# Attention layer as features by tokens: VectorE's pair loop unrolled, two row transfers, two buffers for the group sums, GpSimd's normalising in pieces

**Profile.** One profiled execution on the slowest core, in us unless ns is written; L12 is line 12 of the kernel. 1 busy time (PEld: TensorE's weight loads), 2 busy tenths in 40 slices (PEclk: granted clock), 3 DMA queues, 4 the chain that ended last, 5 costly groups with the idle time before them and its releaser, 6 DMA issues.

```text
span 1763.3 us, 39540 instructions
## 1 busy us (share of the span) xinstructions
PE 1670.4 (95%) x14168; PEld 867.6 (49%) x14168; DVE 1519.8 (86%) x2565; ACT 1363.2 (77%) x2619; POOL 259.0 (15%) x405
## 2 busy tenths in 40 slices
PE   6899999999999999999999999999999999999996
PEld 5777777776444344434343343434343434343442
DVE  6667666768999899989899998989898989998991
ACT  4556655563898798979788887878897979897896
POOL 1122221220000101010110101010101010110102
PEclk9999999999999899999999999999998999999998
DMA  5555565552222323223232313232323223232313
GB/s 180 159 157 186 188 196 180 161 161 80 60 76 65 92 64 87 81 77 93 73 85 70 93 58 93 70 96 67 94 65 86 78 73 93 80 85 69 94 42 80
DMA packets 109970, 175.73 MB, mean 100 GB/s; under 512 B 25916, under 2 KB 54332, under 8 KB 109756
## 3 DMA queue, kind: packets, MB, share of 16 engines
q1 hardware_dynamic: 107356, 164.75, 32.1%
q0 software_dynamic: 2272, 8.26, 1.2%
q10 hardware_dynamic: 128, 0.13, 0.0%
HBM read 103.81 MB, written 67.95 MB: 97 GB/s over the span
## 4 chain that ended last, share of the span: by engine, by line
PE 50%; DVE 13%; issue 7%; DMA 2%; SPq 1%; DVEq 1%; ACT 0%; POOL 0%
PE ps_out L1183 22%; PE ps_scores L1164 15%; PE ps_maxima L187 13%; DVE max_halves L1110 12%; DMA q_stack<-max_lo 2%; SPq L174 1%; PE ps_maxima L1198 1%; DVEq L100 0%; ACT probs L1057 0%; POOL max_lo L1025 0%; DVE rec L1124 0%; DVE o_t_rec L1133 0%; DMA rec_by_row<-o_t_rec 0%; POOL max_hi L1023 0%; SPq L993 0%
## 5 line engine op out<-in xcount | busy, mean ns | idle before, releaser
L1110 DVE TENSOR_REDUCE max_halves<-ps_maxima 128x1 f32<-128x512 f32 x2000 | 1205.0, 678 | 69.5 <-PE ps_maxima L187 55.2
L1057 ACT ACTIVATE probs<-ps_scores 128x512 f32<-128x512 f32 x2048 | 1083.8, 599 | 181.8 <-PE ps_scores L1164 159.5
L1164 PE MATMUL ps_scores<-q_stack,k_stack 50*128 50x512 f32 x2048 | 742.2, 456 | 11.1 <-DMA q_stack<-max_lo 9.8
L187 PE MATMUL ps_maxima<-k_stack,q_stack 48*128 48x512 f32 x2000 | 715.1, 451 | 30.5 <-DVE max_halves L1110 29.1
L1183 PE MATMUL ps_out<-probs,v_tile 128*17 128x344 f32 (+3 forms) x8192 | 607.3, 392 | 0.0
L1164 PEld LDWEIGHTS ps_scores<-q_stack,k_stack 50*128 50x128 f32 x2048 | 336.7, 189 | 246.9 <-ACT probs L1057 175.1
L187 PEld LDWEIGHTS ps_maxima<-k_stack,q_stack 48*128 48x128 f32 x2000 | 330.6, 189 | 237.4 <-DVE max_halves L1110 209.1
L1183 PEld LDWEIGHTS ps_out<-probs,v_tile 128*17 128x17 f32 x8192 | 164.8, 97 | 258.9 <-issue 228.5
L631 DVE TENSOR_TENSOR hl<-hf,hh 128x512 fp32r<-128x512 f32 x128 | 133.8, 1060 | 64.7 <-ACT hh L472 64.7
L471 ACT ACTIVATE hf<-psA,b1c 128x512 f32<-128x512 f32 x128 | 88.4, 690 | 114.5 <-PE psA L711 114.5
L1010 POOL TENSOR_TENSOR max_above<-max_halves 128x16 f32<-128x16 f32 x63 | 13.8, 219 | 955.8 <-DVE max_halves L1110 955.8
(11 more groups left out here) (92 smaller groups left out, 936.0 us busy)
## 6 DMA issues: line engine op xcount, KB each, us to landing
qk_parts<-qk_st SPq DMA_DIRECT2D x128, 256.0 KB
q_stack<-qk_parts SPq DMA_DIRECT2D x128, 128.0 KB
k_stack<-qk_parts SPq DMA_DIRECT2D x128, 128.0 KB
o_by_pair<-o_t SPq DMA_DIRECT2D x63, 256.0 KB, 2.0
v_pairs<-v_st SPq DMA_DIRECT2D x16, 544.0 KB, 6.9
v_tile<-v_pairs SPq DMA_DIRECT2D x64, 136.0 KB
xin<-x SPq DMA_DIRECT2D x16, 512.0 KB, 5.4
xt_in<-x_t SPq DMA_DIRECT2D x16, 512.0 KB, 6.2
```

The lines of the kernel that those rows point to most:

```text
L187: return nc.tensor.matmul(bank, q_stack[rows, qt * P:(qt + 1) * P], k_stack[rows, kh * BANK:(kh + 1) * BANK], start=True, stop=True)
L1057: nc.scalar.activation(pr[:, t % NP, s, :], sc[:, score_bank(it, j, 4 * t + s), :], ACT.Exp, scale=1.0 / D ** 0.5).then_inc(probs_ready, 1)
L1110: nc.vector.tensor_reduce(mpart[:, j % 2, s:s + 1], mx[:, max_bank(j, n), :], AX_X, ALU.max).then_inc(maxima_taken, 1)
L1164: nc.tensor.matmul(sc[:, score_bank(it, j, s), :], ks[r][rows, kt * P:(kt + 1) * P], qs[r][rows, qh * BANK:(qh + 1) * BANK], start=True, s ...
```

**Timings so far.**

- median of 3 runs: 1762.05 us (1760.61 to 1763.78)
- the profiled execution: 1765.28 us, its span 1763.3 us
- TensorE matmul (PE) busy: 1670.4 us, 95% of the span
- VectorE (DVE) busy: 1519.8 us, 86%
- ScalarE (ACT) busy: 1363.2 us, 77%
- GpSimd (POOL) busy: 259.0 us, 15%
- mean granted TensorE clock: 0.972

**Reference program.**

```python
# x: 8 x 1024 x 256, 16 heads of 16; ternary FFN weights, d_ff = 1024
def attn(x, Wq, Wk, Wv):
    q, k, v = ((x @ W.T).reshape(B, S, H, Hd) for W in (Wq, Wk, Wv))
    energy = jnp.einsum('bqhd,bkhd->bhqk', q, k)
    attn = softmax(energy / jnp.sqrt(jnp.float32(256)), axis=-1)
    return jnp.einsum('bhqk,bkhd->bqhd', attn, v).reshape(B, S, D)

def ffn(x, W1, W2, b1, b2):
    h = relu(jnp.einsum('bsd,fd->bsf', x, quantize(W1)) + b1)
    return jnp.einsum('bsf,df->bsd', h, quantize(W2)) + b2

xn = layernorm(x)
out = x + attn(xn, ...) + ffn(xn, ...)
```

**Patch.**

- VectorE's loop over the groups of part B is written out, so it has no register values and no jump back.
- `place_rows` makes two transfers, each for both heads' rows, instead of four; the waits on it count accordingly.
- `numerators`, `rec_by_row` and their semaphore are doubled; a group's parts are loaded in two halves, during two pairs, and GpSimd adds a group one pair later.
- The last reciprocal is taken in two halves of the columns; SyncE issues the first half's row transfers and ScalarE the second's.
- In part A GpSimd's two normalising operations are each split into four pieces of 256 columns, and the rows are no longer broadcast over two halves.

```diff
--- before.py
+++ after.py
@@ -168,11 +168,9 @@
 
 def place_rows(eng, q_stack, mhi, mlo, done):
 
-    for a in range(2):
-        for n, part in enumerate((mhi, mlo)):
-            row = HALF * a + MROW + n
-            eng.dma_start(q_stack[row:row + 1, :].bitcast(F32),
-                          part[a * NT:(a + 1) * NT, :].bitcast(F32)).then_inc(done, 16)
+    for n, part in enumerate((mhi, mlo)):
+        row = MROW + n
+        eng.dma_start(q_stack[row:row + HALF + 1:HALF, :].bitcast(F32), part[:].bitcast(F32)).then_inc(done, 16)
 
 
 def joined(mpart, side):
@@ -408,18 +406,20 @@
 
             def norm_t(k):
 
-                def row(n):
-                    return rows[:, n, :].unsqueeze(1).broadcast_to([P, DH, BLK])
-
                 pool.wait_ge(rows_loaded, 16 * k)
                 pool.wait_ge(xt_loaded[k % 2], 16 * (k // 2 + 1))
                 if k > 1:
                     pool.wait_ge(xt_lo_ready, DH * k)
                 else:
                     pool.wait_ge(w_split, 2)
-                nc.gpsimd.tensor_tensor(xtn[:], xtin[:, k % 2], row(0), ALU.subtract).then_inc(xt_centred, 1)
-                pool.wait_ge(xt_centred, k)
-                nc.gpsimd.tensor_tensor(xtn[:], xtn[:], row(1), ALU.mult).then_inc(xtn_ready, 1)
+                pieces = [(h, slice(c, c + D)) for h in range(DH) for c in range(0, BLK, D)]
+                for h, c in pieces:
+                    nc.gpsimd.tensor_tensor(xtn[:, h, c], xtin[:, k % 2, h, c], rows[:, 0, c],
+                                            ALU.subtract).then_inc(xt_centred, 1)
+                for n, (h, c) in enumerate(pieces):
+                    pool.wait_ge(xt_centred, len(pieces) * (k - 1) + n + 1)
+                    op = nc.gpsimd.tensor_tensor(xtn[:, h, c], xtn[:, h, c], rows[:, 1, c], ALU.mult)
+                op.then_inc(xtn_ready, 1)
 
             for k in range(1, 2 * B):
                 norm_t(k)
@@ -850,8 +850,8 @@
         osb = sb("o_t", [P, BANK])
         sums = sb("sums", [P, QS])
         rec = sb("rec", [P, QS])
-        num = sb("numerators", [P, S])
-        recb = sb("rec_by_row", [P, S])
+        nums = [sb(f"numerators{n}", [P, S]) for n in range(2)]
+        recbs = [sb(f"rec_by_row{n}", [P, S]) for n in range(2)]
         osb_rec = sb("o_t_rec", [P, BANK])
         mneg = sb("max_neg", [2 * NT, P])
         above = sb("max_above", [P, 2 * NT])
@@ -870,7 +870,7 @@
         sums_loaded = sem("sums_loaded")
         rec_ready = sem("rec_ready")
         rec_stored = sem("rec_stored")
-        parts_loaded = sem("parts_loaded")
+        parts_loaded = [sem(f"parts_loaded{n}") for n in range(2)]
         last_inverted = sem("last_inverted")
         last_num_loaded = sem("last_num_loaded")
         last_rec_loaded = sem("last_rec_loaded")
@@ -912,6 +912,19 @@
 
         TURN = STEPS - LEAD
 
+        def last_rec(eng, part):
+
+            eng.wait_ge(last_inverted, part + 1)
+            c = slice(part * D, part * D + D)
+            for h in range(2):
+                for a in range(2):
+                    row = HALF * h + HALF // 2 * a + HD
+                    dst = P - HALF // 2 + HD * a
+                    at = h * BANK + part * D
+                    eng.dma_start(recbs[(NIT - 1) % 2][dst:dst + HD, at:at + D],
+                                  osb_rec[row:row + 1, c].unsqueeze(1).broadcast_to([1, HD, D])
+                                  ).then_inc(last_rec_loaded, 16)
+
         block = ctx.enter_context(nc.Block())
 
         @block.sync
@@ -948,16 +961,17 @@
             def load_parts(grp, pairs):
 
                 sp.wait_ge(rec_stored, 16 * (grp + 1))
-                if grp > 0:
-                    sp.wait_ge(y_added, grp)
+                if grp > 1:
+                    sp.wait_ge(y_added, grp - 1)
                 by_pair = rec_d[grp].rearrange("(j h a q) -> j a h q", j=UN, h=2, a=2)
-                for j in range(pairs):
+                for j in pairs:
                     for a in range(2):
                         row = HALF // 2 * j + HD * a
-                        sp.dma_start(recb[row:row + HD, :], by_pair[j, a].unsqueeze(0).broadcast_to([HD, 2, BANK])
-                                     ).then_inc(parts_loaded, 16)
-                        sp.dma_start(num[row:row + HD, :], o_d[UN * grp + j].rearrange(
-                            "(h a c) q -> a c h q", h=2, a=2)[a, 0:HD]).then_inc(parts_loaded, 16)
+                        sp.dma_start(recbs[grp % 2][row:row + HD, :],
+                                     by_pair[j, a].unsqueeze(0).broadcast_to([HD, 2, BANK])
+                                     ).then_inc(parts_loaded[grp % 2], 16)
+                        sp.dma_start(nums[grp % 2][row:row + HD, :], o_d[UN * grp + j].rearrange(
+                            "(h a c) q -> a c h q", h=2, a=2)[a, 0:HD]).then_inc(parts_loaded[grp % 2], 16)
 
             for r in range(EARLY_PAIRS):
                 load_v(r, r)
@@ -982,16 +996,12 @@
                 if n % UN == 1 and n > UN:
                     store_rec(n // UN - 1, UN)
                 if n % UN == 2 and n > UN:
-                    load_parts(n // UN - 1, UN)
+                    load_parts(n // UN - 1, (0, 1))
+                if n % UN == 3 and n > UN:
+                    load_parts(n // UN - 1, (2, 3))
             store_rec(NIT - 1, UN - 1)
-            load_parts(NIT - 1, UN - 1)
-            sp.wait_ge(last_inverted, 1)
-            for h in range(2):
-                for a in range(2):
-                    row = HALF * h + HALF // 2 * a + HD
-                    dst = P - HALF // 2 + HD * a
-                    sp.dma_start(recb[dst:dst + HD, h * BANK:(h + 1) * BANK],
-                                 osb_rec[row:row + 1, :].unsqueeze(1).broadcast_to([1, HD, BANK])).then_inc(last_rec_loaded, 16)
+            load_parts(NIT - 1, range(UN - 1))
+            last_rec(sp, 0)
             sp.wait_ge(last_added, 1)
             sp.dma_start(out[B - 1, D - HALF // 2:D, :],
                          Y[P - HALF // 2:P, DH * B - 1, :]).then_inc(last_stored, 16)
@@ -1019,7 +1029,7 @@
             def rows(n):
 
                 pool.wait_ge(rows_copied, n)
-                wait(pool, rows_placed[(n - 1) % 2], 0, 0, 64 * ((n - 1) // 2 + 1))
+                wait(pool, rows_placed[(n - 1) % 2], 0, 0, 32 * ((n - 1) // 2 + 1))
                 nc.gpsimd.tensor_copy(mhi[:], mneg[:]).then_inc(row_hi_ready, 1)
                 pool.wait_ge(row_hi_ready, n + 1)
                 nc.gpsimd.tensor_tensor(mlo[:], mneg[:], mhi[:].bitcast(F32), ALU.subtract).then_inc(row_lo_ready, 1)
@@ -1027,7 +1037,8 @@
             def add_group(grp, pairs):
 
                 used = slice(0, HALF // 2 * pairs)
-                pool.wait_ge(parts_loaded, 16 * (4 * UN * grp + 4 * pairs))
+                num, recb = nums[grp % 2], recbs[grp % 2]
+                pool.wait_ge(parts_loaded[grp % 2], 16 * (4 * UN * (grp // 2) + 4 * pairs))
                 nc.gpsimd.tensor_tensor(num[used, :], num[used, :], recb[used, :], ALU.mult).then_inc(o_normed, 1)
                 pool.wait_ge(o_normed, grp + 1)
                 nc.gpsimd.tensor_tensor(Y[used, grp, :], Y[used, grp, :], num[used, :],
@@ -1041,8 +1052,9 @@
                 if n + 1 < PAIRS:
                     join(n + 1)
                     rows(n + 1)
-                if n % UN == UN - 1 and n > UN:
-                    add_group(n // UN - 1, UN)
+                if n % UN == 0 and n > UN:
+                    add_group(n // UN - 2, UN)
+            add_group(NIT - 2, UN)
             add_group(NIT - 1, UN - 1)
             pool.wait_ge(y_stored, 16 * NIT)
 
@@ -1088,13 +1100,14 @@
                 body(it, it == 0, it == NIT - 1)
             copy_o(NIT - 1, UN - 1)
             act.wait_ge(o_copied, PAIRS)
-            act.wait_ge(y_added, NIT - 1)
+            act.wait_ge(y_added, NIT - 2)
             for h in range(2):
                 for a in range(2):
                     row = HALF * h + HALF // 2 * a
                     dst = P - HALF // 2 + HD * a
-                    act.dma_start(num[dst:dst + HD, h * BANK:(h + 1) * BANK],
+                    act.dma_start(nums[(NIT - 1) % 2][dst:dst + HD, h * BANK:(h + 1) * BANK],
                                   osb[row:row + HD, :]).then_inc(last_num_loaded, 16)
+            last_rec(act, 1)
 
         @block.vector
         def _(dve):
@@ -1123,16 +1136,19 @@
                             wait(dve, rec_stored, it, 16, -16)
                             nc.vector.reciprocal(rec[:], sums[:]).then_inc(rec_ready, 1)
 
-            looped(dve, NIT, {16, UN, UN * SLOTS, 16 * UN}, body)
+            for it in range(NIT):
+                body(it, it == 0, it == NIT - 1)
             most = slice(0, P - HALF // 2)
             tail = slice(P - HALF // 2, P)
             dve.wait_ge(sums_loaded, 16 * (PAIRS - 1))
             dve.wait_ge(rec_stored, 16 * (NIT - 1))
             nc.vector.reciprocal(rec[most, :], sums[most, :]).then_inc(rec_ready, 1)
```

(8 more changed lines are left out.)

**Predicted.** The prediction took VectorE's reductions to set the pace in attention; loop edges (42 to 56 us) and row transfers (5 to 10 us) together were taken as 50 us, the rest about nothing, giving 1,711 us, between 1,695 and 1,738 us.

**After the run.** New time over old: 0.9487, so faster.

The kernel after takes 1672.21 us (median of 4 runs, 1670.04 to 1673.28) against 1762.53 us before (1760.61 to 1763.78): ratio 0.9487, 95% interval 0.947 to 0.9503. That is 90 us less, outside the predicted range.

What follows compares the result with a forecast made beforehand.

Steps and rivals of the forecast that it cites:

- GpSimd's pieces: GpSimd's split normalising operations act where TensorE is bound by its own work; with the second buffers 0 to 1 us.
- the edges of VectorE's loop: Where VectorE's loop jumps back in attention, time is lost at 14 edges; unrolling removes it, 42 to 56 us.
- The cost of an edge: Around the jump at 1008.51 us, 11 us hold 12 reductions where 18 should be: 3 to 4 us lost per edge.
- The forecast's steady pace: VectorE in attention: 0.606 us per instruction from 1600 to 1700 us, mostly unrolled, against 0.635 us on average.
- The register instructions between reductions: In VectorE's loop in attention; unrolling removes them along with the edge losses, no separate size given.
- Row transfers: Score matmuls wait 28.5 us (23 waits) on rows; two fewer issues land them 1.3 us earlier: 5 to 10 us.
- Second buffers and the end: Second buffers act where nothing waits, with GpSimd's pieces 0 to 1 us; the end's halved reciprocal brings nothing.
- The strongest rival: Unrolled VectorE stalls loading instructions, 18 places at 4 us, 72 us against 56 saved: 1,775 us; slower had 0.05.

**Why the prediction was wrong.**

The forecast was faster by 51 us, 1,711 us, at the lowest 1,695; it was faster by 90 us. The direction and the main cause were right; two terms were too small, above all the one for GpSimd's pieces, and one was too large.

**Main cause: the edges of VectorE's loop.** A loop of 14 iterations jumps back 13 times, not 14 as the forecast had it. At the jump at 1008.5 us, VectorE stops (1.73 us of issue, then 0.94 us more), TensorE waits for it twice (1.06 and 1.70 us), and its granted clock falls to 1.2 GHz, so that VectorE in turn waits for TensorE. The clock fell after 11 of the 13 jumps, for 3 to 10 us. Writing out the loop alone took the kernel from 1760.6 to 1695.3 us, a loop with half the edges to 1728.4 us. This part of the reasoning held. That the stop itself is code being loaded is inferred: 111 packets loaded instructions with the loop, 90 with half of its jumps and 59 without it.

**The cost of an edge was mis-sized: 3 to 4 us forecast, 5.0 us measured** (65.3 us over 13 jumps). The estimate counted 12 reductions in the 11 us from 1009 to 1020, where 18 should be, at 0.606 us each. That stretch leaves out both ends of the disturbance: from the stop at 1008.5 until VectorE is busy without gaps again at 1020.66 us there are 11 reductions in 12.15 us, where the pace of the kernel after, 0.60 us, would give 20. The 9 missing are 5.5 us. Over all edges the trace says the same: a group of 128 reductions with an edge takes 82.75 us on average, and 77.1 us in the kernel after (77.5 us with the loop alone written out). The two groups whose edge was followed by no fall of the clock (at 929 and 1509 us) took 80.5 and 80.7 us, 3.5 us too much; where the clock stayed low for about 10 us, they took 83.8 to 84.3 us, 6.7 to 7.2 us too much. So the forecast's 3 to 4 us is the price of an edge without the low clock, and an edge costs 2 us more than that on average; that the low clock is the reason follows from comparing these 13 groups.

The forecast's steady pace hid part of this. It took the 100 us from 1600 us as mostly written-out code; in fact the loop's register instructions run until 1669.8 us, and a wait of 1.25 us at 1671.4 us lies in it. Its 1,731 instructions from 500 to 1600 us are the sum of eleven windows, which counts those on a border twice; one window over the whole holds 1,719. Without that the old pace is 0.640 us per instruction instead of 0.635, and the gap to the new one is wider. Last, its terms add up to 47 to 67 us, and it took 50. The register instructions between reductions, whose removal it named without a price, were worth nothing that shows: with 6 of 13 jumps and all register instructions kept, half of the gain came, and its groups without a jump took 77.6 us on average against 77.5 us with no loop at all.

**GpSimd's pieces were the failed step: 0 to 1 us forecast, 24 us measured** (1760.6 to 1736.7 us with the pieces alone), 20.5 us of it before attention begins. The argument was that TensorE is bound by its own work in part A, ahead of attention. That is not quite so: from 60 to 428 us it is busy 353 us of 368, and the 15.3 us between are nearly all a repeated wait for VectorE's `qk_st`, 18 times over the whole of part A, twice after. In the kernel after, TensorE is idle 1.5 us of the corresponding stretch, and the first scores come 20.5 us earlier. VectorE was late because its `hl` subtraction, 0.69 us normally, took up to 2.89 us while a GpSimd operation of 2.4 to 2.7 us ran. The profile before had said so: `hl` had a mean of 1060 ns and a median of 692. Whether it is the shorter operations or the dropped broadcast that frees VectorE was not tested apart.

**Row transfers: 5 to 10 us forecast, no gain measured.** The waits of the score matmuls on the rows (28.5 us in 23) were real and went away, but such a wait only counts when VectorE, which sets the pace, then stands still. With the loop there, two transfers alone made the kernel 1.3% slower (1781.6 against 1760.6 us); in the kernel after, four or two transfers give 1671.4 and 1672.2 us.

**Second buffers and the end: nothing forecast, nothing measured.** With single buffers and the old end, and the rest of the change, the kernel took 1669.9 us. The 17.2 us after the last scores became 17.3 us. But rows and buffers were each taken back only with the other in place. With the loop alone written out, attention still took 6.2 us more than in the kernel after, and no run tells whether rows, buffers or pieces removed that.

**The strongest rival**, that written-out code makes VectorE stall while it is loaded, did not come about: VectorE was busy for 1099.97 of the 1100 us from 500 to 1600 us, and the instruction packets fell from 111 to 60. (Its own numbers, 72 us lost against 56 saved, give 1,778 us and not 1,775.)

Of the 90 us, then, about 65 come from the loop and about 24 from the pieces; the two ratios multiply to 0.9485, and the whole was 0.9487, with 6 to 7 us of uncertainty on each part. Left open: why two row transfers leave TensorE longer at 1.2 GHz in the looped kernel (102 us instead of 82 us in the profiles of attention), which goes with its longer time.

**What to carry to other kernels.**

Before calling a stage bound by one engine, compare the mean duration of each operation of the other engines with its usual duration: an operation that is stretched by half is being held, and the wait it passes on is found in the list of waits under another name. Price a periodic stall over whole periods: take an instruction that comes once per iteration, and compare its distance with and without the stall. That includes the time at the lower clock, which a few microseconds around the jump do not. Waits of an engine that does not set the pace are not a gain to be added.

**What the runs showed of the hardware.**

A jump back of VectorE's loop was followed by 1.73 us of issue, while 3 to 5 more packets of instructions were loaded per jump; 13 such jumps cost 65 us, about 3.5 us where TensorE's granted clock stayed up and as much as 7.2 us where it fell to 1.2 GHz for about 10 us. Register instructions before each reduction cost nothing that shows (a group took 77.6 us with them and 77.5 us without). A VectorE subtraction with both inputs in SBUF took up to 2.89 us instead of 0.69 us beside a GpSimd operation, while one with an input in PSUM (`qk_st`, 0.68 us at 211.17) ran beside the same operation unstretched; all 64 of these took 0.675 to 0.692 us. A kernel in which TensorE idled less in attention (37 us instead of 41) nevertheless spent more time at 1.2 GHz (102 us instead of 82) and was slower.
